# Two written-out counting rounds and two inverse-iteration steps in an eigenvector stage

### What does this kernel compute?

```python
def _L0_gnn_ref(features, A, W1, b1, W2, b2):
    deg = jnp.sum(A, axis=0) + jnp.sum(A, axis=1) - jnp.diagonal(A)
    d_inv_sqrt = jnp.where(deg > 0, jax.lax.rsqrt(deg), 0.0)
    L = jnp.diag(deg) - A
    L_norm = d_inv_sqrt[:, None] * L * d_inv_sqrt[None, :]
    _, U = jnp.linalg.eigh(L_norm)
    agg = jnp.einsum('mn,bnd->bmd', U.T, features)
    h = jax.nn.relu(agg @ W1 + b1)
    out = h @ W2 + b2
    return jnp.einsum('nm,bmd->bnd', U, out)

x = _layernorm(x + _L0_gnn_ref(x, adj, L0_gnn_W1, L0_gnn_b1, L0_gnn_W2, L0_gnn_b2), axis=-1)
x = _layernorm(x + _L1_gnn_ref(x, adj, ...), axis=-1)    # two convolutions, then LSTMs over windows
x = _layernorm(x + _L2_gnn_ref(x, adj, ...), axis=-1)    # graph attention
x = _layernorm(x + _L3_gnn_ref(x, L3_gnn_W, adj), axis=-1)  # four masked attention heads
```

### What was edited?

The number of refining rounds goes from three to two, and they are written out rather than looped. After the first vector, two steps of inverse iteration are made with the pivots that are already there. For that F and G get a column more, the pivot at the joint is summed into a column of its own, the inverse pivots are masked before F and G are made from them, and the tile `scale` holds the inverse of the diagonal factor.

```diff
--- before.py
+++ after.py
@@ -17,7 +17,8 @@
 REFLECTIONS = N - 1
 LEVELS = 7
 SHIFTS = 16
-ROUNDS = 3
+ROUNDS = 2
+SOLVES = 2
 LOW, HIGH = -0.1251, 2.1253
 SEEN = 3.0e-6
 SPARK = 1.0e-12
@@ -367,8 +368,12 @@
     gam = sb("gam", [N, N])
     hit = sb("hit", [N, N])
     upto = sb("upto", [N, N])
-    F = sb("F", [N, N])
-    G = sb("G", [N, N])
+    F = sb("F", [N, N + 1])
+    G = sb("G", [N, N + 1])
+    scale = sb("scale", [N, N])
+    ahead = sb("ahead", [N, N])
+    behind = sb("behind", [N, N])
+    inner = sb("inner", [N, N])
     Y = sb("Y", [N, N])
     Yb = sb("Yb", [N, N])
     YT = sb("YT", [N, N])
@@ -389,7 +394,7 @@
     yT_ready = sem("yT_ready")
     yT_copied = sem("yT_copied")
     u_ready = sem("u_ready")
-    (LO, H, C, RS, TOP, TOP2, NN, RT, RN, SCORE, SG, MID) = range(12)
+    (LO, H, C, RS, TOP, TOP2, NN, RT, RN, SCORE, SG, MID, PIVOT) = range(13)
 
     def col(j):
         return small[:, j:j + 1]
@@ -422,6 +427,8 @@
             nc.gpsimd.memset(weight[:, 2:3], 0.5).then_inc(tables, 1)
             nc.gpsimd.memset(Rd[:, N - 1:N], 0.0).then_inc(tables, 1)
             nc.gpsimd.memset(G[:], 0.0).then_inc(tables, 1)
+            nc.gpsimd.memset(F[:], 0.0).then_inc(tables, 1)
+            nc.gpsimd.memset(Ru[:, 0:1], 0.0).then_inc(tables, 1)
             pool.wait_ge(kept_part, 1)
             for level in range(LEVELS):
                 nc.gpsimd.tensor_tensor(joins[level][:], overlap[:], borders[level][:], ALU.mult).then_inc(joins_ready, 1)
@@ -497,7 +504,7 @@
         def _(v):
             V = nc.vector
             t = Tally(v, dve)
-            v.wait_ge(tables, 10)
+            v.wait_ge(tables, 12)
             t.step(V.tensor_tensor(nE2[:], E[:], E[:], ALU.mult))
             t.step(V.tensor_scalar(nE2[:], nE2[:], 1.0e-30, -1.0, ALU.max, ALU.mult))
             down, up = Tally(v, down_step), Tally(v, up_step)
@@ -542,21 +549,13 @@
             v.wait_ge(passed_summed, 1)
             t.step(V.tensor_scalar(col(LO), outP[:, 0:1], wide, LOW, ALU.mult, ALU.add))
             t.step(V.memset(col(H), wide / (SHIFTS + 1)))
-            bases = [x.value for x in (t, down, up)]
-            pers = (8, 2 * (half - 1), 2 * (half - 1) + 1)
-            with v.Fori(0, ROUNDS) as r:
-                for x, base, per in zip((t, down, up), bases, pers):
-                    x.value = base + r * per
-
+            for r in range(ROUNDS):
                 t.step(V.tensor_scalar(shift[:], frac[:], col(H), col(LO), ALU.mult, ALU.add))
                 count_below()
 
                 t.step(V.tensor_scalar(shift[:], count[:], index[:], 0.0, ALU.is_le, ALU.add, accum_out=col(C)))
                 t.step(V.scalar_tensor_tensor(col(LO), col(C), col(H), col(LO), ALU.mult, ALU.add))
                 t.step(V.tensor_scalar(col(H), col(H), 1.0 / (SHIFTS + 1), None, ALU.mult))
-            for x, base, per in zip((t, down, up), bases, pers):
-                x.value = base + ROUNDS * per
-
             t.step(V.scalar_tensor_tensor(col(MID), col(H), 0.5 * (SHIFTS + 1), col(LO), ALU.mult, ALU.add))
             t.step(V.tensor_scalar(a[:], D[:], col(MID), None, ALU.subtract))
 
@@ -580,24 +579,40 @@
             t.step(V.tensor_tensor(gam[:], Dd[:], Du[:], ALU.add))
             t.step(V.tensor_tensor(gam[:], gam[:], a[:], ALU.subtract))
 
-            t.step(V.scalar_tensor_tensor(F[:], gam[:], -1.0, gam[:], ALU.mult, ALU.min))
-            t.step(V.reduce_max(col(TOP), F[:], AX_X))
-            t.step(V.scalar_tensor_tensor(gam[:], F[:], col(TOP), rank[:], ALU.is_ge, ALU.mult))
-            t.step(V.reduce_max(col(TOP2), gam[:], AX_X))
-            t.step(V.tensor_scalar(hit[:], gam[:], col(TOP2), None, ALU.is_equal))
-            t.step(V.tensor_tensor_scan(upto[:], ones[:], hit[:], 0.0, ALU.mult, ALU.add))
+            t.step(V.scalar_tensor_tensor(Y[:], gam[:], -1.0, gam[:], ALU.mult, ALU.min))
+            t.step(V.reduce_max(col(TOP), Y[:], AX_X))
+            t.step(V.scalar_tensor_tensor(inner[:], Y[:], col(TOP), rank[:], ALU.is_ge, ALU.mult))
+            t.step(V.reduce_max(col(TOP2), inner[:], AX_X))
+            t.step(V.tensor_scalar(hit[:], inner[:], col(TOP2), None, ALU.is_equal))
+            t.done(V.tensor_tensor_scan(upto[:], ones[:], hit[:], 0.0, ALU.mult, ALU.add))
+            t.step(V.tensor_tensor_reduce(out=ahead[:], in0=gam[:], in1=hit[:], scale=1.0, scalar=0.0, op0=ALU.mult,
+                                          op1=ALU.add, accum_out=col(PIVOT)))
             t.done(V.tensor_scalar(gam[:], upto[:], -1.0, 1.0, ALU.mult, ALU.add))
-            t.step(V.scalar_tensor_tensor(F[:], Rd[:], -1.0, E[:], ALU.mult, ALU.mult))
-            t.step(V.tensor_tensor(F[:], F[:], gam[:], ALU.mult))
-            t.step(V.scalar_tensor_tensor(G[:, 1:N], Ru[:, 1:N], -1.0, E[:, 0:N - 1], ALU.mult, ALU.mult))
-            t.step(V.tensor_tensor(G[:, 1:N], G[:, 1:N], upto[:, 0:N - 1], ALU.mult))
-            t.done(V.tensor_tensor_scan(reversed_columns(Y[:], N), reversed_columns(F[:], N),
+            t.step(V.tensor_tensor(Ru[:, 1:N], Ru[:, 1:N], upto[:, 0:N - 1], ALU.mult))
+            t.step(V.tensor_tensor(Rd[:], Rd[:], gam[:], ALU.mult))
+            t.done(V.scalar_tensor_tensor(G[:, 1:N], Ru[:, 1:N], -1.0, E[:, 0:N - 1], ALU.mult, ALU.mult))
+            t.done(V.scalar_tensor_tensor(F[:, 1:N + 1], Rd[:], -1.0, E[:], ALU.mult, ALU.mult))
+            t.step(V.tensor_tensor(scale[:], Rd[:], Ru[:], ALU.add))
+            t.done(V.scalar_tensor_tensor(scale[:], scale[:], col(PIVOT), hit[:], ALU.mult, ALU.add))
+            t.done(V.tensor_tensor_scan(reversed_columns(ahead[:], N), reversed_columns(F[:, 1:N + 1], N),
                                         reversed_columns(hit[:], N), 0.0, ALU.mult, ALU.add))
-            t.step(V.tensor_tensor_scan(Yb[:], G[:], hit[:], 0.0, ALU.mult, ALU.add))
-            t.step(V.tensor_tensor(Y[:], Y[:], Yb[:], ALU.add))
+            t.step(V.tensor_tensor_scan(behind[:], G[:, 0:N], hit[:], 0.0, ALU.mult, ALU.add))
+            t.step(V.tensor_tensor(Y[:], ahead[:], behind[:], ALU.add))
             t.step(V.tensor_tensor(Y[:], Y[:], hit[:], ALU.subtract))
+            for _ in range(SOLVES):
+                t.done(V.tensor_tensor_scan(ahead[:], F[:, 0:N], Y[:], 0.0, ALU.mult, ALU.add))
+                t.step(V.tensor_tensor_scan(reversed_columns(behind[:], N), reversed_columns(G[:, 1:N + 1], N),
+                                            reversed_columns(Y[:], N), 0.0, ALU.mult, ALU.add))
+                t.step(V.tensor_tensor(inner[:], ahead[:], behind[:], ALU.add))
+                t.step(V.tensor_tensor(inner[:], inner[:], Y[:], ALU.subtract))
+                t.step(V.tensor_tensor(inner[:], inner[:], scale[:], ALU.mult))
+                t.done(V.tensor_tensor_scan(reversed_columns(ahead[:], N), reversed_columns(F[:, 1:N + 1], N),
+                                            reversed_columns(inner[:], N), 0.0, ALU.mult, ALU.add))
+                t.step(V.tensor_tensor_scan(behind[:], G[:, 0:N], inner[:], 0.0, ALU.mult, ALU.add))
+                t.step(V.tensor_tensor(Y[:], ahead[:], behind[:], ALU.add))
+                t.step(V.tensor_tensor(Y[:], Y[:], inner[:], ALU.subtract))
             t.wait()
-            V.tensor_tensor_reduce(out=F[:], in0=Y[:], in1=Y[:], scale=1.0, scalar=0.0, op0=ALU.mult, op1=ALU.add,
+            V.tensor_tensor_reduce(out=inner[:], in0=Y[:], in1=Y[:], scale=1.0, scalar=0.0, op0=ALU.mult, op1=ALU.add,
                                    accum_out=col(NN)).then_inc(norm2_ready, 1)
             v.wait_ge(sum_row_ready, 1)
             t.done(V.tensor_tensor_reduce(out=gam[:], in0=sumP[:, 0:N], in1=Y[:], scale=1.0, scalar=0.0,
```

### What did one profiled run look like?

One profiled execution on the slowest core, in us unless ns is written; L12 is line 12 of the kernel. 1 busy time (PEld: TensorE's weight loads), 2 busy tenths in 40 slices (PEclk: granted clock), 3 DMA queues, 4 the chain that ended last, 5 costly groups with the idle time before them and its releaser, 6 DMA issues.

```text
span 1472.2 us, 24898 instructions
## 1 busy us (share of the span) xinstructions
PE 1049.8 (71%) x6161; PEld 862.0 (59%) x6161; DVE 1125.0 (76%) x5634; ACT 803.6 (55%) x2921; POOL 173.0 (12%) x464
## 2 busy tenths in 40 slices
PE   5777777777655600006998779988789978899875
PEld 4666666666544500005797566976668966679754
DVE  6888888888799889994457785576865578845687
ACT  3555555555322200003677866767767778677786
POOL 2111111111200000001011110111020120201111
PEclk9999999999986555557999999999899989999998
DMA  0000000000123400004000011000030000100001
GB/s 2 1 1 1 1 1 1 1 1 1 37 54 101 115 1 1 0 1 115 1 1 1 2 32 57 1 2 1 1 88 1 2 1 1 30 1 1 1 1 29
DMA packets 45246, 25.51 MB, mean 17 GB/s; under 512 B 1921, under 2 KB 44066, under 8 KB 45090
## 3 DMA queue, kind: packets, MB, share of 16 engines
q1 hardware_dynamic: 45090, 23.81, 5.8%
HBM read 15.42 MB, written 8.39 MB: 16 GB/s over the span
## 4 chain that ended last, share of the span: by engine, by line
PE 31%; DVE 11%; ACT 8%; issue 3%; POOL 1%; DMA 0%; DVEq 0%; POOLq 0%; ACTq 0%; SPq 0%
PE P L1101 11%; PE P L1109 6%; PE P L1049 6%; PE P L1054 2%; ACT x L1203 2%; ACT S L1271 2%; DVE stats L1310 2%; DVE S L1382 1%; DVE top L1387 1%; PE P L1163 1%; DVE t L1400 1%; PE P L1118 1%; PE P L1147 1%; POOL t L1037 1%; ACT t L1251 1%
## 5 line engine op out<-in xcount | busy, mean ns | idle before, releaser
L193 PE MATMUL productP<-M,ident_tail 128*128 128x127 f32 (+63 forms) x254 | 87.3, 441 | 71.2 <-DVE M L313 71.2
L1101 PE MATMUL P<-t,WihT 128*128 128x128 f32 (+1 forms) x832 | 119.4, 290 | 10.9 <-POOL t L1037 10.9
L1109 PE MATMUL P<-step_h,WhhT 128*128 128x128 f32 (+2 forms) x768 | 123.4, 304 | 0.0
L193 PEld LDWEIGHTS productP<-M,ident_tail 128*128 128x128 f32 x254 | 63.6, 311 | 95.0 <-DVE M L313 95.0
L1101 PEld LDWEIGHTS P<-t,WihT 128*128 128x128 f32 x832 | 109.9, 191 | 14.5 <-POOL t L1037 13.7
L1223 ACT ACTIVATE gate_i<-P,half_bias 128x128 f32<-128x128 f32 (+3 forms) x160 | 69.2, 433 | 88.9 <-PE P L1109 65.0
L1030 POOL TENSOR_TENSOR rstd<-variance,minus_half 128x4 f32<-128x4 f32 x64 | 64.5, 1008 | 430.8 <-DVE variance L1320 430.8
L1109 PEld LDWEIGHTS P<-step_h,WhhT 128*128 128x128 f32 x768 | 108.9, 191 | 4.5 <-DVE step_h L1353 0.7
L464 PE MATMUL sumP<-ident_tail,Yb 128*128 128x128 f32 x1 | 0.5, 473 | 153.2 <-DVE Yb L627 153.2
L190 PE MATMUL tailP<-ident_tail 128*128 128x128 f32 (+63 forms) x254 | 87.7, 443 | 19.9 <-DVE ident_tail L297 8.8
L1340 DVE SCALAR_TENSOR_TENSOR gate_i<-gate_i,gate_g 128x128 f32<-128x128 f32 (+2 forms) x96 | 36.1, 376 | 83.7 <-ACT gate_g L1223 83.7
(11 more groups left out here) (326 smaller groups left out, 3222.5 us busy)
## 6 DMA issues: line engine op xcount, KB each, us to landing
x_here<-x SPq DMA_DIRECT2D x16, 256.0 KB, 3.1
feature_products<-made SPq DMA_DIRECT2D x16, 256.0 KB, 2.4
xin<-x SPq DMA_DIRECT2D x16, 256.0 KB, 2.9
xw<-feature_products SPq DMA_DIRECT2D x16, 256.0 KB, 3.2
out<-y SPq DMA_DIRECT2D x16, 256.0 KB, 2.3
W<-L_gnn_W SPq DMA_DIRECT2D x3, 64.0 KB
Wqkv<-L_gnn_W SPq DMA_DIRECT2D x1, 192.0 KB
Wg<-L_gnn_Wg SPq DMA_DIRECT2D x2, 64.0 KB
```

The costliest lines, as they stand in the source:

```text
L193: pe.matmul(productP[:, remaining], tails, M[:, remaining], start=True, stop=True).then_inc(product_ready, 1)
L1101: last = pe.matmul(place, c["WihT"][:, p - 1, gate * H:(gate + 1) * H], sources(s, p, t), start=bank not in fresh, stop=not t, skip_group_ ...
L1109: last = pe.matmul(gate_place(s, p, t, gate), c["WhhT"][:, p - 1, gate * H:(gate + 1) * H], step_h[s][:, 0:G * windows(p)], start=False, s ...
```

### How long did it take before?

| | before |
|---|---|
| median of 3 runs | 1474.07 us |
| the profiled execution: span | 1472.2 us |
| VectorE busy in the span | 1125.0 us (76%) |
| TensorE busy in the span | 1049.8 us (71%) |
| ScalarE busy in the span | 803.6 us (55%) |
| VectorE busy, 530 to 600 us | 65.03 of 70 us |
| VectorE busy, 600 to 640 us | 40.00 of 40 us |
| TensorE, ScalarE and GpSimd busy, 530 to 640 us | 0.00 us |

### Did it help?

The kernel now needs 3.2% less time.

The changed kernel takes 1427.86 us, the median of 4 runs (1425.19 to 1429.75), beside 1473.61 us for the kernel before (4 runs, 1472.52 to 1478.42). By the medians that is a gain of 45.75 us. The ratio is put at 0.9675 with a 95% interval of 0.9654 to 0.9695, which of 1473.61 us is a gain of 47.9 us, between 45 and 51. The predicted time was 1427 us.

What follows compares the result with a forecast made beforehand. VectorE was taken to bound the kernel before the layers. Removed pass and turns, -53.9 us, plus solves and preparation, +7.0 us, gave -46.9 us from 1474.07 us: 1427 us, between 1421 and 1434.

Steps and rivals of the forecast that it cites:

- What bounds the stage: Before the layers, TensorE waited 153.2 us for VectorE's Yb; a microsecond taken from VectorE's sequence comes off the end.
- The rounds: On VectorE, removing one of three counting passes and the loop takes off 46.6 + 7.3 = 53.9 us.
- one pass of work is thus 46.6 us: Length of a VectorE counting pass, read from the second looped pass less 3.04 us idle; the third agreed.
- Written out, the code has none: The loop's two turns on VectorE, 4.21 and 3.04 us, were claimed to vanish in written-out code.
- The two solves and their preparation: Work added on VectorE: two solves of 3.2 us each, 6.4 us, and about 0.6 us of preparation, together 7.0 us.
- The layers behind should only move earlier: Layers after the stage keep their length, as TensorE still idles most of 100 us and returns from the same low clock.
- The ways to a slower kernel that were feared: Layers granted clock 0.88, 58 us more, kernel 1485 us; or fetch stalls up to 4 us a pass; slower: chance 0.01.

### Why was the prediction right, and where its terms were off?

**What bounds the stage: right.** The prediction took VectorE's dependent sequence to be the only thing that TensorE waits for before the layers, so that each microsecond taken from it comes off the end. TensorE's wait for VectorE, in front of the stage's last matmuls, fell from 153.2 to 104.1 us, and the copy of U, the stage's last instruction but one, started at 616.77 instead of 666.57 us, 49.8 us earlier. The layers' first matmul came 7.4 us behind that copy before and 7.5 us after. The interval of the ratio, 0.9654 to 0.9695, is a gain of 45 to 51 us and holds 49.8 us, though the medians (1473.61 and 1427.86 us) are only 45.75 us apart.

**The main cause** is the removed counting pass: 45.5 us of plain VectorE work in the open, beside 10.8 us that the loop itself cost in its three passes and 6.9 us that the solves and their preparation put back. Two kernels that differ in nothing but one written-out round end the stage 45.3 us apart (655.57 and 610.28 us) with the vector made as before the change, and 45.4 us apart (662.62 and 617.21 us) with the two solves.

**The rounds, predicted -53.9 us, measured -56.3 us.** The term was 46.6 us for the removed pass and 7.3 us for the two turns of the loop. The step that was mis-sized is "one pass of work is thus 46.6 us". It is the length of a looped pass, and it was charged for the removed pass alone; the two passes that stay were taken to keep it. Written out, a pass takes 45.5 us: in a looped pass there are four places where the two instructions start 0.45 us apart instead of 0.15 us, 1.2 us in all, of which the profile shows 0.21 to 0.25 us each as idle. The pass became 1.1 us shorter, 2.2 us on the two that stay, and the 0.22 us of idle behind the loop went too: together the missing 2.4 us. The three rounds written out with nothing else changed saved 10.4 us of 1477.2 us (interval 0.9900 to 0.9946) and 11.0 us in the stage: 7.25 us in turns and the rest in the passes and at the loop's edges.

**"Written out, the code has none" of the turns: right.** The price of a turn goes with the jump back. With each of the two rounds in a loop that runs once, the edges had 0.34 and 0.21 us of idle; with both in one loop the turn had 3.08 us, while entering and leaving that loop left 0.21 and 0.22 us. In all three turns that the traces hold, exactly one packet of instructions moved, and the pass started again 1.9 to 2.0 us behind it. The turns differ in the time ahead of the packet: 1.1 us in the turn of 3.04 us and 1.2 us in that of 3.08 us, both with no data moving around the packet, and 2.2 us in the turn of 4.21 us, in which data took 45.5% of the DMA engines' time. That the data held the packet up fits these rows and was not tried. The Trainium skill, page "Runtime: NRT & Kernel Launch", section "Instruction fetch mechanics", says that prefetch is sequential and that a taken branch to a page that is not held forces a DMA fetch first; the packet in each turn, with the pass behind it, agrees with that. The page "Advanced Engine Details and Errata" of the Trainium skill, section "Control Flow Timing", gives about 108 ns for a compare-and-branch. The edges that do not jump back, with 0.21 to 0.34 us including the wait for the instruction before, are near that scale; the turns are 28 to 39 times as long, so what they cost is not the branch instruction.

**The two solves and their preparation, predicted +7.0 us, measured +6.9 us.** A solve took 3.18 us where 3.2 us was summed from a scan pair of 0.78 us and steps of 0.33 us; the preparation took 0.5 us more than before, where 0.6 us was guessed. With two rounds written out and the vector made as before the change, the stage ended 6.5 us earlier, and there 0.35 us of new idle stood ahead of the norm. Nothing of the added work was hidden.

**"The layers behind should only move earlier": nearly.** In the profiled executions they took 2.6 us more, which the prediction put at nothing. One microsecond of it can be seen. In TensorE's timeline the fourth group of matmuls in the layers, against UT, took 1.02 us before and 1.91 us after the change:

```profile
680.10 1.02 PE L1068 MATMUL P<-t,UT 128*128 128x512 f32 x2
```

```profile
630.71 1.91 PE L1083 MATMUL P<-t,UT 128*128 128x512 f32 x2
```

The next rows, of 2 us each, give time, TensorE busy, granted clock, DMA share and GB/s. The first is of the kernel before, 12 to 14 us behind the copies; the two others are of the changed kernel, 12 to 16 us behind them:

```profile
679.06:681.06 2.00, 2.00 (x11) 0.82 0.01 2
```

```profile
629.26:631.26 2.00, 2.00 (x9) 0.50 0.07 19
631.26:633.26 2.00, 2.00 (x10) 0.70 0.00 0
```

Through the pause the clock was at its lower level of 1.2 GHz (0.50). It rose to the full 2.4 GHz some 12.7 us behind the copies before the change and some 15.2 us behind them after it (worked out from the mean clocks of these rows, 0.82 and 0.70), while TensorE was busy without a break both times, and the matmuls that follow start about 1 us later for it. It follows no part of the change. The group against UT took 1.38 us when the changed kernel was run again, 1.02 us with its two rounds in a loop, and 1.68 us with three rounds and the solves, whose pause is nearly as long as before the change; with two rounds written out and the vector made as before it took 1.05 us. The first three are:

```profile
631.01 1.38 PE L1083 MATMUL P<-t,UT 128*128 128x512 f32 x2
```

```profile
636.93 1.02 PE L1091 MATMUL P<-t,UT 128*128 128x512 f32 x2
```

```profile
676.92 1.68 PE L1083 MATMUL P<-t,UT 128*128 128x512 f32 x2
```

The other 1.5 us lie in layers whose length spreads over 805 to 812 us in eight executions of seven kernels, with no order that follows the change. The longer ones go with a lower granted clock and a busier TensorE: 0.95 and 688 us busy in the shortest, 0.93 and 699 us in the longest. The predicted total came within a microsecond by luck: 2.4 us too little was taken off the rounds, 2.6 us in the layers were not foreseen, and the two cancel.

**The ways to a slower kernel that were feared.** One was that the layers would be granted a lower clock throughout, 0.88 instead of 0.95, for 58 us more. The mean from the copies to the end was 0.94 after and 0.95 before. The other was that straight code is fetched with stalls of up to 4 us a pass. With two rounds or with three written out, no idle time stood in or between the passes.

**What stays open.** The short idle times in looped passes stand already in a first pass, so they are not from repeating, and they are absent from loops whose waits compare with constants. The DMA view ties them to the supply of instructions. In the third pass before the change, which has the DMA queues to itself, they end at 553.88, 563.46, 573.03 and 582.60 us, and a packet of instructions moves 0.7 us behind each, at 554.57, 564.12, 573.69 and 583.26 us; the pass's only other packet moves right behind the turn, at 549.2 us. The GB/s row from 553 to 555 us, in slices of 0.05 us, shows the first:

```profile
GB/s 0 0 0 0 0 0 0 0 0 0 0 0 0 0 0 0 0 0 0 0 0 0 0 0 0 0 0 0 0 0 0 164 0 0 0 0 0 0 0 0
```

Such packets alone do not stall VectorE. With three rounds written out they come half as often, at 543.09 and 561.64 us in the third pass, and no idle time stands near them. The looped body has some 524 instructions, 258 of them register instructions that compute what a wait compares with; a written-out pass has about half as many. So the idle times stand only where the two meet, computed waits and a point where a further packet of instructions is due. Whether it is the arithmetic or the longer stream of code that stalls there was not tried.

### What carries over to other kernels?

Where one engine works through a chain of small dependent instructions and all others wait, its timeline can be added up by starts, and a change priced to within some tenths of a microsecond; take the length of a kept part in the form it will have, not in the one it has. A loop of a few long passes on such an engine costs more than its turns: here 3 to 4 us for each jump back and another 1.1 us in each pass whose waits are computed. Before crediting the last two or three microseconds to a change, look at how much the rest of the program spreads.

### What did the runs show that was not expected?

- A jump back cost 3.04 to 4.21 us on VectorE, with one packet of instructions moved in each of three, 1.9 to 2.0 us ahead of the new pass; a loop edge without the jump left 0.21 to 0.34 us of idle.
- A pass with waits on computed values had four idle times of 0.21 to 0.25 us, one every 9.6 us and each 0.7 us ahead of a packet of instructions, and they cost 0.30 us each from start to start; with constants there were none.
- After a pause of TensorE, the moment at which the full clock was granted lay some 12.7 us behind the copies in one execution and 15.2 us in another, with the same work in front of it.
- The layers, whose code is the same in all the kernels, took 805.1 to 811.7 us in eight executions, with TensorE busy for 688 to 699 us of it and a mean granted clock from 0.95 down to 0.93.
